# Narrow columns of the second pair of token tiles by seven products, with the low part of its tokens by an adding transfer

## The edit

The second pair's narrow columns go through `narrow_products` as those of the later pairs do, and `product_1` of that pair's wide columns is put between its fifth and sixth narrow product. The narrow operands T1, T3 and T2 are made in the first pair, T2 now in another place; T2 is also split there, T3, T1 and T4 at the start of the second pair. The low part of the second pair's tokens no longer comes from VectorE (`split_x`): ScalarE writes minus the high part (`negate_x`), and a transfer issued by GpSimd adds the tokens from memory to it. `product_5` of the second pair's wide columns stands two products earlier, and `product_3` and the additions after it stand as in the later pairs.

```diff
-        TN_ORDER = (T1, T3, T2, T4)
+        TN_PLACE = {T1: C11, T2: C22, T3: C12, T4: C21}
+        TN_ORDER = (T2, T3, T1, T4)
...
-            def load_pair(j):
+            def load_pair(j, splits=None):
 
                 sp.wait_ge(s_made, 4 * j)
                 for odd in range(2):
-                    sp.wait_ge(x_split[odd], j)
+                    if splits is None:
+                        sp.wait_ge(x_negated[odd], 1)
+                    else:
+                        sp.wait_ge(x_split[odd], splits)
                     sp.dma_start(stage[:, odd, :], tokens[2 * j + odd]).then_inc(x_here[odd], 16)
...
-            with sp.Fori(0, PAIRS - 2) as j:
-                load_pair(j + 2)
+            load_pair(2)
+            store(0)
+            with sp.Fori(1, PAIRS - 2) as j:
+                load_pair(j + 2, j + 2)
                 store(j)
             store(PAIRS - 2)
             store_last(PAIRS - 1)
...
+            for odd in range(2):
+                pool.wait_ge(x_negated[odd], 1)
+                pool.dma_start(st_low[:, odd, :, :].rearrange("p k c -> p (k c)"), tokens[2 + odd],
+                               accum_op=ALU.add).then_inc(x_added[odd], 16)
...
+            def negate_x(odd):
+
+                nc.scalar.activation(st_low[:, odd, :, :].rearrange("p k c -> p (k c)"), stage[:, odd, :], ACT.Copy,
+                                     scale=-1.0).then_inc(x_negated[odd], 1)
...
-                steady = not first and not second
-                if not first:
+                steady = not first
+                if steady:
                     round_next(j, S4, p3_done)
                 if second:
                     round_tn(T1, t1n_made)
-                    round_tn(T3, t3n_made)
-
-                    act.wait_ge(narrow_ready, 2)
-                    round_tn(T2, t2n_made)
...
+                if second:
+                    round_tn(T4, t4n_made)
...
-                if not steady:
+                if first:
                     act.wait_ge(p2_done, j + 1)
                     round_x(j + 1, 0)
+                    negate_x(0)
...
-                if not steady:
-                    if not first:
-                        act.wait_ge(stored[0], 16 * j)
+                if first:
                     act.wait_ge(tails_done, j + 1)
                     copy(rows_tail, tails(GH, SEC_AT)).then_inc(tails_out, 1)
...
+                if first:
+                    negate_x(1)
 
                 if not first:
                     act.wait_ge(stored[0], 16 * j)
@@ -776,7 +791,10 @@
                 copy(rows[:, 0, wide_at(0)], bank(BANK_A)).then_inc(a_out, 1)
                 if first:
                     round_next(j + 1, S2, p6_done)
+                    act.wait_ge(narrow_ready, 1)
+                    round_tn(T2, t2n_made)
                     round_next(j + 1, S3, p7_done)
+                    round_tn(T3, t3n_made)
                 if not last:
                     round_next(j + 1, S1, p5_done)
 
@@ -1063,7 +1081,7 @@
...
-                if not first:
-                    split_s(j, S1)
-                if steady:
-
-                    dve.wait_ge(r1n_read, j - 1)
-                    dve.wait_ge(p6n_done, j - 1)
-                    add_sums(narrow[:, 0, 1, :], narrow_bank(BANK_NB), narrow[:, 1, 0, :]).then_inc(u2n_read, 1)
-                if not first:
-                    split_s(j, S4)
                 if second:
-
-                    dve.wait_ge(gate_again, 64)
-                    make_tn(C11, C12, C11, t1n_made)
-                    make_tn(C12, C22, C12, t3n_made)
-                    split_tn(T1)
-
-                    make_tn(C11, C22, C11, t2n_made)
                     split_tn(T3)
                 if steady:
-
-                    dve.wait_ge(p7n_done, j - 1)
+                    split_s(j, S1)
+                if second:
+                    split_tn(T1)
+                if steady:
+
+                    dve.wait_ge(r1n_read, j)
+                    dve.wait_ge(p6n_done, j)
+                    add_sums(narrow[:, 0, 1, :], narrow_bank(BANK_NB), narrow[:, 1, 0, :]).then_inc(u2n_read, 1)
+                if second:
+                    dve.wait_ge(t2n_made, 1)
+                    make_tn(C21, C21, C22, t4n_made)
+                if steady:
+                    split_s(j, S4)
+
+                    dve.wait_ge(p7n_done, j)
                     add_sums(narrow[:, 1, 1, :], narrow_bank(BANK_NB), narrow[:, 1, 0, :]).then_inc(u3n_read, 1)
+                if second:
+                    split_tn(T4)
...
                     add_sums(narrow[:, 1, 1, :], narrow_bank(BANK_NC), narrow[:, 1, 1, :]).then_inc(r22n_read, 1)
...
-                if turning:
+                if turning or second:
                     add_u3()
                     add_r22()
                 if first:
                     split_t(T4, C11)
-                if second:
-                    split_tn(T2)
-
-                    make_tn(C11, C21, C11, t4n_made)
-                    next_s(S1)
-                    next_s(S2)
-                    next_s(S3)
...
-                if turning:
+                if first:
+                    dve.wait_ge(gate_again, 64)
+                    make_tn(C11, C12, C11, t1n_made)
+
+                if turning or second:
                     split_s(j + 1, S2)
                 if last:
                     add_r22()
                 dve.wait_ge(v_rounded, j + 1)
                 low_part(vt[ER2:2 * ER2, :, :], vt_plain[:, :, :], vt[0:ER2, :, :]).then_inc(vt_ready, 1)
-                if not steady:
+                if first:
                     add_r22()
-                if second:
-                    split_tn(T4)
-                if not last:
-                    split_x(j + 1, 0)
-                if first:
                     next_s(S1)
                     next_s(S2)
-                if second:
-                    split_s(j + 1, S2)
+                    make_tn(C12, C22, C12, t3n_made)
+                    dve.wait_ge(t1n_made, 1)
+                    make_tn(C22, C22, C11, t2n_made)
+                elif not last:
+                    split_x(j + 1, 0)
 
                 if steady:
                     dve.wait_ge(tails_done, j + 1)
                     add_sums(rows_tail, tails(GH, SEC_AT), narrow[:, :, :, GH:SEC_AT]).then_inc(tails_out, 1)
-                if second:
-                    split_s(j + 1, S3)
                 if first:
                     next_s(S3)
                     next_s(S4)
@@ -1288,18 +1298,23 @@
                 add_sums(rows[:, 1, wide_at(1)], bank(BANK_D), rows[:, 1, wide_at(1)]).then_inc(d_out, 1)
                 dve.wait_ge(b_done, j + 1)
                 add_sums(rows[:, 1, wide_at(0)], bank(BANK_B), rows[:, 1, wide_at(0)]).then_inc(b_out, 1)
-                if turning:
+                if turning or second:
                     split_s(j + 1, S3)
-                if not last:
+                if steady and not last:
                     split_x(j + 1, 1)
                 if first:
                     split_s(j + 1, S2)
-                    split_s(j + 1, S3)
+                    split_tn(T2)
                 dve.wait_ge(c_done, j + 1)
                 add_sums(rows[:, 0, wide_at(1)], bank(BANK_C), rows[:, 0, wide_at(1)]).then_inc(c_out, 1)
+                if first:
...
             pair(0, first=True)
+
+            for odd in range(2):
+                dve.sem_inc(x_split[odd], 1)
             pair(1, second=True)
...
+            def product_1(j):
+                of_x(BANK_A, 0, 0, cw_high[B11], cw_low[B11], True).then_inc(p1_done, 1)
+
+            def narrow_products(j, second):
+
+                if second:
+                    pe.wait_ge(x_added[0], 16)
+                else:
+                    pe.wait_ge(x_split[0], j + 1)
                 narrow_of_x(BANK_NA, 0, 0, cn_high[B11], cn_low[B11], True).then_inc(p1n_done, 1)
 
+                if second:
+                    pe.wait_ge(tn_split, TN_ORDER.index(T2) + 1)
                 pe.wait_ge(s_split, 4 * j + S_NO[S2])
                 narrow_of_s(BANK_NB, S2, tn_high[T2], tn_low[T2], True).then_inc(p6n_done, 1)
 
...
-                pe.wait_ge(u2n_read, j - 1)
+                pe.wait_ge(u2n_read, j)
+                if second:
+                    pe.wait_ge(tn_split, TN_ORDER.index(T3) + 1)
                 pe.wait_ge(s_split, 4 * j + S_NO[S3])
                 narrow_of_s(BANK_NB, S3, tn_high[T3], tn_low[T3], False).then_inc(p7n_done, 1)
 
                 pe.wait_ge(tails_out, j)
+                if second:
+                    pe.wait_ge(tn_split, TN_ORDER.index(T1) + 1)
                 pe.wait_ge(s_split, 4 * j + S_NO[S1])
                 narrow_of_s(BANK_NC, S1, tn_high[T1], tn_low[T1], True).then_inc(p5n_done, 1)
-
-                pe.wait_ge(u3n_read, j - 1)
+                if second:
+
+                    pe.wait_ge(a_out, j)
+                    product_1(j)
+                    pe.wait_ge(tn_split, TN_ORDER.index(T4) + 1)
```

(101 more changed lines are left out.)

## The computation

```python
def _L0_cond_ref(x, language_ids, W, Wr, A, B):
    base = jnp.einsum('btd,od->bto', x, W)
    logits = jnp.einsum('btd,ed->bte', x, Wr)      # plus 5.0 at the row's language
    topw, topi = jax.lax.top_k(logits, 2)
    gates = ...                                     # softmax of the two, spread over 8 experts
    h = jnp.einsum('btd,erd->bter', x, A)
    return base + 2.0 * jnp.einsum('bter,bte,eor->bto', h, gates, B)

def _L0_ffn_ref(x, W, b, A, Bm, Wr):
    base_out = jnp.einsum('bsi,oi->bso', x, W) + b
    gates = jax.nn.softmax(jnp.einsum('bsi,ei->bse', x, Wr), axis=-1)
    proj_r = jnp.einsum('bsi,eri->bser', x, A)
    lora_out = jnp.einsum('bser,eor->bseo', proj_r, Bm)
    return base_out + jnp.einsum('bse,bseo->bso', gates * 2.0, lora_out)

x = x + _L0_ffn_ref(_L0_cond_ref(x, ...), ...)      # x: 2048 tokens x 1024, float32
```

## Baseline

| | |
|---|---|
| median of 3 runs | 323.02 us |
| profiled execution, first to last instruction | 321.9 us |
| TensorE busy | 318.2 us (99%) |
| VectorE busy | 262.5 us (82%) |
| ScalarE busy | 128.2 us (40%) |
| GpSimd busy | 11.3 us (3%) |
| granted TensorE clock, mean | 1.000 |
| chain that ended last | PE 98%, DMA 1% |

### Profiler output for the unedited kernel

How to read it: one execution, slowest core, us unless ns; L and a number is a source line. 1 busy time by engine, 2 the same in 40 slices (tenths; PEclk the granted TensorE clock), 3 DMA queues, 4 the chain that set the end, 5 groups by cost and what they waited for, 6 DMA issues and landing times.

```text
span 321.9 us, 5996 instructions
## 1 busy us (share of the span) xinstructions
PE 318.2 (99%) x2246; PEld 311.9 (97%) x2246; DVE 262.5 (82%) x609; ACT 128.2 (40%) x258; POOL 11.3 (3%) x13
## 2 busy tenths in 40 slices
PE   8999999999999999999999999999999999999996
PEld 5999999999999899899999999999999999999996
DVE  3999999798799778988968968878895987888543
ACT  3872836495147236325412503421251350333111
POOL 1001003700000000000000000000000000000000
DMA  7999000000000312700330150051025006002003
GB/s 266 419 404 290 3 2 0 2 0 2 0 2 0 132 24 46 260 3 0 109 154 1 60 201 0 0 191 70 0 74 187 0 21 239 0 0 110 24 0 130
DMA packets 10704, 27.59 MB, mean 86 GB/s; under 512 B 3166, under 2 KB 4702, under 8 KB 10688
## 3 DMA queue, kind: packets, MB, share of 16 engines
q1 hardware_dynamic: 10256, 26.83, 23.5%
q10 hardware_dynamic: 432, 0.53, 0.5%
HBM read 18.97 MB, written 8.39 MB: 85 GB/s over the span
## 4 chain that ended last, share of the span: by engine, by line
PE 98%; DMA 1%; DVE 0%; issue 0%
PE sums L1310 98%; DMA in<-part 1%; PE sums L1571 0%; DVE rows L1069 0%; DVE b_high L806 0%
## 5 line engine op out<-in xcount | busy, mean ns | idle before, releaser
L1310 PE MATMUL sums<-b_high,a_high 128*128 128x256 f32 (+1 forms) x224 | 45.3, 286 | 0.3 <-DVE b_high L806 0.3
L1310 PE MATMUL sums<-b_low,a_high 128*128 128x256 f32 (+1 forms) x224 | 45.2, 286 | 0.0
L1310 PE MATMUL sums<-b_high,a_low 128*128 128x256 f32 (+1 forms) x224 | 45.0, 286 | 0.0
L1310 PEld LDWEIGHTS sums<-b_high,a_high 128*128 128x128 f32 x224 | 34.7, 189 | 1.0 <-ACT a_high L549 0.8
L1310 PEld LDWEIGHTS sums<-b_low,a_high 128*128 128x128 f32 x224 | 34.7, 189 | 0.0
L1310 PEld LDWEIGHTS sums<-b_high,a_low 128*128 128x128 f32 x224 | 34.6, 188 | 0.0
L1310 PE MATMUL sums<-t_high,s_high 128*128 128x354 f32 x96 | 31.3, 326 | 0.0
L1310 PE MATMUL sums<-t_low,s_high 128*128 128x354 f32 x96 | 31.1, 324 | 0.0
L1310 PE MATMUL sums<-t_high,s_low 128*128 128x354 f32 x96 | 31.1, 324 | 0.0
L1069 DVE TENSOR_TENSOR rows<-sums,rows 128x354 f32<-128x354 f32 x48 | 24.4, 522 | 4.1 <-PE sums L1310 3.4
L1310 PE MATMUL sums<-ct_low,st_high 128*128 128x244 f32 (+1 forms) x80 | 25.6, 320 | 0.0
(11 more groups left out here) (151 smaller groups left out, 845.8 us busy)
## 6 DMA issues: line engine op xcount, KB each, us to landing
stage<-tokens SPq DMA_DIRECT2D x14, 512.0 KB, 4.0
out<-rows SPq DMA_DIRECT2D x14, 512.0 KB, 4.9
in<-part SPq DMA_DIRECT2D x7, 585.0 KB, 8.8
in<-part SPq DMA_DIRECT2D x4, 777.0 KB, 14.0
in<-part SPq DMA_DIRECT2D x4, 265.0 KB, 16.4
rows<-tokens SPq DMA_DIRECT2D x2, 512.0 KB, 13.6
out<-rows SPq DMA_DIRECT2D x3, 192.0 KB, 2.3
c_plain<-gate_proj SPq DMA_DIRECT2D x1, 544.0 KB, 18.0
```

What stands on the lines that cost most here:

```text
L1310: return nc.tensor.matmul(out_, lhs, rhs, start=start, stop=stop, skip_group_check=True)
```

## Timing with the edit

Change in run time: +1.8%.

The kernel takes 328.71 us (median of 5 runs, 328.03 to 330.24) against 323.17 us for the kernel before on the same chip: a ratio of 1.0175, interval 1.0154 to 1.0196, 5.5 us slower. The profiled execution spans 327.4 us, before 321.9 us.

What follows compares the result with a forecast made beforehand. TensorE, busy 99% of the span, was taken to bound the kernel; 1.1 us saved against some 4.8 us of waits for VectorE gave 3.6 us slower, 326.5 us, range 324.4 to 328.5, with 0.74 for slower by over 0.5%.

Steps and rivals of the forecast that it cites:

- The saving, forecast at 1.1 us: Second pair on TensorE: 48 plain matmuls (10.65 us) become seven narrow products (9.53 us), 1.1 us less, 321.9 us without waits.
- VectorE at work without a pause: Under the second pair's matmuls: VectorE, back to back from 124.30 to past 135 before, gets operands ready later than wanted.
- T2 forecast for 132.4: Low part of T2 from VectorE, ready near 132.4, while the second narrow product wants it at 129.1.
- the second product's sum for 136.6: VectorE's read-out behind an output sum and four low parts, at 136.6; TensorE would reach the fourth product at 135.1.
- The waits: TensorE before the second and fourth narrow products: 3.3 and 1.5 us; some 4.8 us with the small operand's wait.
- The wait for the first pair's small operand: First pair: its small operand is held up by VectorE's first weight difference, 0.1 to 0.3 us.
- the forecast loss: Whole kernel: waits of some 4.8 us against 1.1 us saved, written as 3.6 us slower.
- That every wait of TensorE there is VectorE's: First and second pair: all waits counted, some 4.8 us, were for operands or read-outs by VectorE.
- The adding transfers, forecast to have several microseconds of slack: Transfers adding tokens for the second pair: several microseconds of slack behind VectorE, so left at nothing.
- the sum ended with the second pair: The forecast's sum: 1.1 us saved and some 4.8 us of waits up to the second pair, no later term.

## Review

### Why the prediction was right in its direction and too small

**What sets the loss.** TensorE stands still because the operands of the second pair's seven narrow products come too late, in the first place from VectorE. In the trace after the change the second product starts 3.0 us late, for the low part of T2 (2.85 us of it idle), and the fourth 1.4 us late, for a sum that VectorE reads out behind other low parts: 4.4 us, against 1.1 us saved. With the low part of the pair's tokens put back on VectorE, 2.3 us more work ahead of T2, the standstill grew from 2.85 to 5.12 us and the kernel took 331.92 us instead of 328.71. With VectorE's and ScalarE's work on T1, T2 and T3 cut to one column and no adding transfer, TensorE did not wait and the kernel took 323.42 us, as long as the kernel before on that chip (323.39).

**The saving, forecast at 1.1 us: right.** In that kernel without waits the stretch from the second to the third pair was 1.03 us shorter than before, and the last matmul came 1.02 us earlier.

**VectorE at work without a pause, T2 forecast for 132.4 and the second product's sum for 136.6: right.** The trace has 132.34 and 136.47. The waits were forecast at 3.3 and 1.5 us and were 3.0 and 1.4. The wait for the first pair's small operand, forecast at 0.1 to 0.3 us, was 0.42. By its own terms, 3.3 and 1.5 less 1.1, the forecast loss is 3.7 us; 3.6 was written.

**That every wait of TensorE there is VectorE's: incomplete.** The forecast did not look at what stands behind. With VectorE's work on T1, T2 and T3 cut, the kernel still took 326.95 us, since ScalarE, busy without a pause, read the first product's sum out 1.8 us too late. With ScalarE's rounding of the three cut too, it took 325.3 us, and the second adding transfer came 1.27 us too late. That last wait came with the cut: as VectorE was done earlier, the third pair's loads were issued at 127.61 us instead of 129.81, ahead of the adding transfer, which then took 10.6 us instead of 5.3 to 5.5.

**The adding transfers, forecast to have several microseconds of slack and priced at nothing: the price was right for the change, in part by luck.** The second landed 8 us before it was read, but the first at 127.4 to 127.6, only some 0.5 us before the product that reads it started at 128.01. And the second was early because VectorE's lateness held the third pair's loads back behind it. On the kernel before, with nothing else of the change, the transfers cost 3.8 us (327.34 against 323.58 us): there the loads were issued first, and the second adding transfer took 8.4 us. In the profiled run of 326.54 us TensorE waited 0.19 and 2.50 us for the two. The Trainium skill's page DMA: Bandwidth & Descriptors, section Anatomy of one DMA, fits a transfer issued by GpSimd as 2.0 us plus its bytes at 436 GB/s, an estimate of 3.2 us for these 512 KB. The trace does not agree: these transfers, which add, took 5.3 us at best.

**The step that failed: the sum ended with the second pair.** The forecast was a loss of 3.6 us and the change cost 5.5. Two terms were left out. The larger is the last store: the forecast's sum has no term for it, and its 192 KB landed 3.1 us after issue instead of 1.9, so that 3.8 us instead of 2.6 passed from the last matmul to the end. It is not the adding transfers: with them alone the store took 1.9 us, and in the two kernels with seven products and no adding transfer it took 3.0. In all six programs with seven products in the second pair it took 2.9 to 3.1 us, and two packets of instructions fall into this stretch; in the two programs with plain narrow columns there it took 1.9 us, with one such packet. That these packets hold the store up was not tested, and the cause stays open. The smaller is the clock: after the standstill TensorE ran at 1.2 GHz for 3.4 us, of which 0.5 us shows in the products from the fourth on. The 1.2 us of the store and the 0.5 us of the clock, with 0.2 us that the later pairs took longer, make up the difference of 1.9 us. The range, to 328.5, was passed by 0.2.

**What the clock was worth.** With the standstill filled by idle matmuls the clock stayed at 2.4 GHz in the traced stretch and the kernel took 328.44 us, 0.3 us less than the change by the medians, or 0.7 us less by what each adds to the kernel before on its own chip. In the trace it is a side effect, because the third product, slowed, ends in time that the fourth would wait through anyway. But the clock differs from one execution to the next: the five runs of the change took 328.03 us at a mean clock of 0.998, 328.63 and 328.71 at 0.995, 329.46 at 0.990 and 330.24 at 0.987. Only one of them has a trace, so the clock's full price is not shown; the fastest run would have lain inside the range. The clock is not the main cost, as even that run is 4.9 us slower than the kernel before.

### What to carry to other kernels

Before work is moved ahead of a bound engine, write down when each operand is wanted and when the helper's queue, in its order, will have it; here that list gave both waits to 0.3 us. Do the list for every helper and transfer, not only for the first one that is late: ScalarE stood right behind VectorE here and showed only when VectorE's work was cut. Do it again after each cut, since an engine that is done earlier also lets transfers go earlier, and here the loads then got ahead of the adding transfer. And follow the sum to the last byte stored, since 1.2 us there took as much as the change could ever save.

### What was not expected of the hardware

- An adding transfer of 512 KB took 5.3 to 5.6 us when no load of tokens was issued right ahead of it, and 8.4 to 10.6 us when 1 MB of plain loads was issued 0.5 to 0.7 us ahead of it. The plain loads landed in 4.6 to 4.7 us at the median when they went first, and in 6.7 us behind the adding transfer.
- The clock does not fall by the length of the standstill alone: it was at 1.2 GHz for 3.4 us after a standstill of 1.8 us (326.95 us, VectorE's work cut) and at 2.4 GHz throughout in the profiled execution with a standstill of 2.5 us (the transfers alone), whose mean clock was 1.000. Two other executions of that kernel had a mean clock of 0.995.
- A store of the same size at the end of the kernel landed after 1.9 us in both programs with plain narrow columns in the second pair and after 2.9 to 3.1 us in all six programs with seven products there. The cause is open.
